# Last tiles in a pipeline, finished output scaled ahead of the last adds, and one gather of 144 fetched row by row by the sync engine

**Trace summary.** How to read it: one execution, slowest core, us unless ns; L and a number is a source line. 1 busy time by engine, 2 the same in 40 slices (tenths; PEclk the granted TensorE clock), 3 DMA queues, 4 the chain that set the end, 5 groups by cost and what they waited for, 6 DMA issues and landing times.

```text
span 2101.7 us, 43018 instructions
## 1 busy us (share of the span) xinstructions
PE 1868.0 (89%) x11181; PEld 1140.9 (54%) x11181; DVE 1379.8 (66%) x4732; ACT 610.1 (29%) x1405; POOL 1534.3 (73%) x1646
## 2 busy tenths in 40 slices
PE   7888998989989988988979898989998998998997
PEld 4454454455445445544545565556555665565564
DVE  6677777777777777777745555665655565555555
ACT  5143324323333333333322222222222222222222
POOL 3777777777777777777647777777777777777775
PEclk9899999999999999999968999999989899899998
DMA  6333333333333333333322222222222222222223
GB/s 192 92 98 94 93 94 100 94 92 93 97 96 93 94 96 98 93 94 94 84 80 70 71 70 70 71 71 71 70 70 71 70 71 70 71 71 70 70 71 84
DMA packets 141855, 179.46 MB, mean 85 GB/s; under 512 B 60517, under 2 KB 99941, under 8 KB 141450
## 3 DMA queue, kind: packets, MB, share of 16 engines
q0 software_dynamic: 77376, 132.16, 23.5%
q1 hardware_dynamic: 63162, 41.80, 7.5%
q10 hardware_dynamic: 1168, 3.64, 0.5%
HBM read 169.39 MB, written 7.95 MB: 84 GB/s over the span
## 4 chain that ended last, share of the span: by engine, by line
issue 21%; DMA 18%; POOL 18%; PE 16%; DVE 15%; DVEq 2%; SPq 2%; POOLq 1%; ACT 0%
POOL rows L562 18%; DMA rows<-h_rows,idx 17%; DVE prod L1011 8%; PE ps L702 4%; DVE prod L1007 4%; PE ps L708 3%; PE ps L717 2%; PE ps L672 2%; PE ps L907 1%; DMA edge_in<-in_edge 1%; DVEq L1020 1%; PE ps L698 1%; PE ps L911 1%; PE ps L893 1%; PE ps L897 1%
## 5 line engine op out<-in xcount | busy, mean ns | idle before, releaser
L562 POOL DMA_INDIRECT rows<-h_rows,idx x1612 | 1528.1, 948 | 551.6 <-issue 427.4
L576 ACT ACTIVATE hidden<-ps 128x128 f32<-128x128 f32 (+1 forms) x808 | 244.8, 329 | 1267.7 <-PE ps L673 506.9
L1007 DVE TENSOR_TENSOR prod<-ps,rows 128x256 f32<-128x256 f32 x806 | 338.5, 420 | 362.5 <-DMA rows<-h_rows,idx 151.8
L1011 DVE TENSOR_TENSOR prod<-ps,rows 128x288 f32<-128x288 f32 (+1 forms) x1612 | 573.3, 397 | 0.0
L717 PE MATMUL ps<-sel,part 128*128 128x96 f32 (+2 forms) x2828 | 399.6, 272 | 74.6 <-DVE acc L1024 65.7
L717 PEld LDWEIGHTS ps<-sel,part 128*128 128x128 f32 (+2 forms) x2828 | 346.4, 180 | 185.3 <-ACT part L583 98.5
L702 PE MATMUL ps<-weights,hidden 128*128 128x192 f32 x1612 | 412.2, 384 | 29.4 <-DVE prod L1011 26.2
L702 PEld LDWEIGHTS ps<-weights,hidden 128*128 128x128 f32 x1612 | 284.1, 210 | 168.7 <-ACT hidden L576 84.5
L708 PE MATMUL ps<-prod,whot 128*32 128x416 f32 (+1 forms) x3232 | 362.3, 523 | 0.2 <-issue 0.2
L1024 DVE TENSOR_TENSOR acc<-acc,ps 128x256 f32 (+1 forms) x404 | 155.6, 385 | 249.4 <-issue 211.1
L698 PE MATMUL ps<-weights,hidden 64*128 64x224 f32 x1612 | 270.5, 413 | 18.9 <-DVE prod L1011 15.4
(11 more groups left out here) (162 smaller groups left out, 999.2 us busy)
## 6 DMA issues: line engine op xcount, KB each, us to landing
edge_in<-in_edge SPq DMA_DIRECT2D x101, 256.0 KB
rows<-h_rows,idx POOLq DMA_INDIRECT x1612
edge_in<-in_edge SPq DMA_DIRECT2D x202, 20.0 KB
h_rows<-h_out SPq DMA_DIRECT2D x46, 80.0 KB, 1.6
idx<-in_src SPq DMA_DIRECT2D x202, 4.0 KB
h_rows<-base SPq DMA_DIRECT2D x5, 400.0 KB, 6.8
attr<-in_attr ACTq DMA_DIRECT2D x1, 1616.0 KB, 11.2
out<-acc SPq DMA_DIRECT2D x4, 400.0 KB, 3.8
```

What stands on the lines that cost most here:

```text
L562: pool.indirect_dma_start(out=rows[:, q, h], out_offset=None, in_=h_dram[l][0:n_nodes], in_offset=bass.IndirectOffsetOnAxis(ap=idx[:, par, ...
L576: act.activation(hidden[:, q * wide:(q + 1) * wide], hid_ps[:, q * wide:(q + 1) * wide], ACT.Silu, scale=scale).then_inc(e.hidden, 1)
L1007: dve.tensor_tensor(prod[:, q, :, 0:2 * S].rearrange("p h (k c) -> p h k c", k=2), w[:, :, 0:2 * S].rearrange("p h (k c) -> p h k c", k=2) ...
L1011: ins_ = dve.tensor_tensor(prod[:, q, h, 2 * S:layer.pn].rearrange("p (k i c) -> p k i c", k=layer.k, i=3), spread(w[:, h, 2 * S:layer.wn] ...
```

**Old kernel.**

- time, median of 3 (us): 2103.27 (2102.72 to 2106.68)
- the profiled execution (us): 2103.47, span 2101.7
- busy: PE, DVE, POOL, ACT (us): 1868.0 (89%), 1379.8 (66%), 1534.3 (73%), 610.1 (29%)
- gathers (L562): 1612, 948 ns each, 551.6 us idle before them
- chain that ended last: issue 21%, DMA 18%, POOL 18%, PE 16%, DVE 15%

**Reference program.**

```python
    hid = silu(edge_scalars @ fc_w1 * _inv(R))
    w1, w2, w3, w4, w5 = jnp.split(hid @ fc_w2 * _inv(FC_HID), [64, 128, 160, 192], axis=-1)
    es, ev = h_s[edge_src], h_v[edge_src]
    m_s1 = w1 * es * e0
...
    agg_s = jax.ops.segment_sum(mid_s, edge_dst, num_segments=n) * inv_nn
    agg_v = jax.ops.segment_sum(mid_v, edge_dst, num_segments=n) * inv_nn
    o_s = agg_s @ lin2_ws * a * _inv(S_MID)
...
x = _layernorm(x + layer0(x, ...))
x = _layernorm(x + layer1(x, ...))
```

**Change tried.** In each layer one gather of every 18 iterations (the second half of the last group of the 18th) is left out on GpSimd. In its place the sync engine reads the 128 indices into registers, four at a time, and issues one DMA per row, 8 rows in each of 16 iterations, into a buffer of its own; in the 18th iteration it copies the buffer into the row buffer, and GpSimd's gather of the first half follows that copy. The loop of GpSimd is unrolled 18 times, that of the sync engine in the second layer entirely. Behind the loop of each layer the sums of the first late tile are issued in three parts between the last blocks; between the layers the first late tile runs ahead of the second in the order of VectorE and ScalarE, and the stores of early tiles go out five at a time from another buffer, after the last block was summed. In the second layer the early tiles' deviation is taken before the last but one add, and VectorE's share of them is scaled between the last two adds; each late tile is normalized by itself.

```diff
+FAR = 18
+FAR_ROWS = 8
...
+    n_far = max(0, n_iter - 4) // FAR
+    late_pair = bool(ahead and n_late == 2)
...
+        g_rows = flat_prod[:, early * 96:early * 96 + NB * D].rearrange("p (t c) -> p t c", t=NB)
...
+                far_fetch(i, 0)
                 for q in range(Q):
                     hold(sp, e.rows[q], 32 * i)
+            def far_list(k):
+                c = k % 2 * P
+                sp.dma_start(far_idx[:, c:c + P],
+                             ins["src"][FAR * (k + 1)][:, 2 * Q - 1:2 * Q].rearrange("p o -> o p"),
+                             allow_slow_non_contiguous=True).then_inc(far_listed, 16)
+
+            def far_fetch(i, part):
+                k, j = divmod(i - 1, FAR)
+                if k >= n_far:
+                    return
+                if j == FAR - 1 and part == 0:
+                    return
+                if j == FAR - 1:
+                    hold(sp, e.far[k], 16 * P)
+                    hold(sp, e.prod, i * Q)
+                    sp.dma_start(rows[:, Q - 1, 1], far_rows[:]).then_inc(e.far_copied, 16)
+                    return
+                if j == 0 and part == 0:
+                    hold(sp, e.rows[Q - 1], 32 * i)
+                    hold(sp, far_listed, 16 * (l * n_far + k + 1))
+                    if k + 1 < n_far:
+                        far_list(k + 1)
+                for p in range(FAR_ROWS * j + 4 * part, min(FAR_ROWS * j + FAR_ROWS, P), 8):
+                    c = k % 2 * P + p
+                    _, nodes4 = nc.values_load_multi_w_load_instructions(
+                        far_idx[0:1, c:c + 4], engines=[mybir.EngineType.SP], min_val=0, max_val=n_nodes - 1)
+                    for m, node in enumerate(nodes4):
+                        sp.dma_start(far_rows[p + m:p + m + 1], h_dram[l][bass.ds(node, 1)]).then_inc(e.far[k], 16)
...
+                if n_far:
+                    far_list(0)
...
+                    far_fetch(i, 1)
             else:
-                body(1, 0)
-                with sp.Fori(2, n_iter - 2, 2) as i:
-                    body(i, 1)
-                    body(i + 1, 0)
+                for i in range(1, n_iter - 1):
+                    body(i, (i + 1) % 2)
+                    far_fetch(i, 1)
...
-            def body(i, par):
+            def body(i, par, far=None):
                 hold(pool, e.index[par], 8 * i + 16 - 8 * par)
                 for q in groups(i):
                     hold(pool, e.prod, i * Q + q - Q + 1)
-                    for h in range(2):
+                    whole = far is None or q < Q - 1
+                    if not whole:
+                        hold(pool, e.far_copied, far)
+                    for h in range(2 if whole else 1):
                         pool.indirect_dma_start(
                             out=rows[:, q, h], out_offset=None, in_=h_dram[l][0:n_nodes],
                             in_offset=bass.IndirectOffsetOnAxis(ap=idx[:, par, 2 * q + h:2 * q + h + 1], axis=0),
-                        ).then_inc(e.rows[q], 16)
-
-            looped2(pool, n_iter, body)
+                        ).then_inc(e.rows[q], 16 if whole else 32)
+
+            body(0, 0)
+            if n_far:
+                with pool.Fori(0, n_far) as k:
+                    for j in range(FAR):
+                        body(k * FAR + (j + 1), (j + 1) % 2, far=k * 16 + 16 if j == FAR - 1 else None)
+            if n_iter - 3 > 1 + FAR * n_far:
+                with pool.Fori(1 + FAR * n_far, n_iter - 3, 2) as i:
+                    body(i, 1)
+                    body(i + 1, 0)
+            for i in range(1 + FAR * n_far + (n_iter - 3 - FAR * n_far) // 2 * 2, n_iter):
+                body(i, i % 2)
...
-            act.activation(tiny[:], zero[:], ACT.Sqrt if l else ACT.Sigmoid).then_inc(table_asked, 1)
+            if l == 0:
+                act.activation(tiny[:], zero[:], ACT.Sigmoid).then_inc(table_asked, 1)
+            elif early:
+                act.wait_ge(n2_var, early)
+                act.activation(std2[:, 0, 0:early], stat2[:, 0:early, 1], ACT.Sqrt, bias=eps[:]).then_inc(n2_std, 1)
...
+            if late_pair:
+                gate(early, own_cell(early))
+                general_gates()
+                root(early, early)
+                act.activation(tiny[:], zero[:], ACT.Sigmoid).then_inc(table_asked, 1)
+                gate(early + 1, own_cell(early + 1))
+                turned_copied(early)
+                root(early + 1, early + 1)
+                rows_out(early)
+                turned_copied(early + 1)
+                rows_out(early + 1)
...
+                ahead_ps = late_in(0)[0] if l == 0 else late_sums(early)
                 if ahead:
                     pe.wait_ge(e.added, ahead_blocks)
-                    if l == 0:
-                        node_in(pe, early, *late_in(0))
-                    else:
+                    if l == 1:
                         wait(pe, n2_read, early)
-                        node_sums(pe, 1, early, late_sums(early))
+                    node_sums(pe, l, early, ahead_ps, (0,))
                     left += 1
                 block_placed(n_pairs - 2, 0)
                 block_sums(n_pairs - 1, 1)
+                if ahead:
+                    node_sums(pe, l, early, ahead_ps, (1,))
                 block_placed(n_pairs - 1, 1)
+                if ahead:
+                    node_sums(pe, l, early, ahead_ps, (2,))
+                    if l == 0:
+                        x_turned(pe, early, late_in(0)[1])
...
+                if l == 1:
+                    deviation2(dve, std2[:, 0, 0:early], n2_std)
+                add(n_pairs - 2)
+                if l == 1:
+                    scalings2(dve)
+                add(n_pairs - 1)
                 if ahead and l == 0:
                     scaled_in(dve, early, late_in(0)[0], own_cell(early), n1_xrow).then_inc(n1_scaled, 1)
-                add(n_pairs - 2)
                 if ahead and l == 1:
                     node_rows(dve, early, late_sums(early), link)
+                    late_row(dve, early)
...
+            if late_pair:
+                if general:
+                    scale_late(early)
+                    scale_late(early + 1)
+                residual(early)
+                norm(early)
+                if not general:
+                    scale_late(early + 1)
+                turned_copied(early)
+                residual(early + 1)
+                norm(early + 1)
+                turned_copied(early + 1)
+                based_late(early)
+                based_late(early + 1)
...
+        def late_row(dve, t):
+
+            m = rows_of(t)
+            dve.wait_ge(n2_late_std, t - early + 1)
+            dve.reciprocal(std2[0:m, 1, t:t + 1], std2[0:m, 0, t:t + 1]).then_inc(n2_late, 1)
+            dve.wait_ge(n2_late, t - early + 1)
+            dve.tensor_scalar(result[t][0:m], result[t][0:m], stat2[0:m, t, 0:1], std2[0:m, 1, t:t + 1],
+                              ALU.subtract, ALU.mult).then_inc(n2_out_late, 1)
...
+            hold(sp, n0_stored, 16 * n_steps)
...
-            for t in range(early):
-                hold(sp, g_out, t + 1)
-                sp.dma_start(h_dram[1][bass.ds(aside + t * P, P)], loop_cell(t).h).then_inc(g_stored[t % 2], 16)
+            hold(sp, edge[0].zsum, n_pairs)
+            for t in range(0, early, NB):
+                k = min(NB, early - t)
+                hold(sp, g_out, t + k)
+                d = h_dram[1][bass.ds(aside + t * P, k * P)].rearrange("(t p) c -> p t c", p=P)
+                sp.dma_start(d, g_rows[:, 0:k]).then_inc(g_stored, 16)
             for t in range(early, n_rows):
                 hold(sp, n1_out_act, t - early + 1)
                 sp.dma_start(h_dram[1][t * P:t * P + rows_of(t)], own_cell(t).h).then_inc(late_stored, 16)
+            hold(sp, g_stored, 16 * -(-early // NB))
+            hold(sp, late_stored, 16 * n_late)
...
+            if early:
+                act.wait_ge(g2_var, 1)
+                act.activation(std2[:, 3, 0:early], stat2[:, 0:early, 1], ACT.Sqrt, bias=eps[:]).then_inc(g2_std, 1)
+                act.wait_ge(n2_norm, 2)
+                for t in by_act:
+                    act.activation(result[t], result[t], ACT.Identity, bias=std2[:, 2, t:t + 1],
+                                   scale=std2[:, 1, t:t + 1]).then_inc(n2_out_act, 1)
+            for t in range(early, n_rows):
+                m = rows_of(t)
+                act.wait_ge(n2_late_var, t - early + 1)
+                act.activation(std2[0:m, 0, t:t + 1], stat2[0:m, t, 1:2], ACT.Sqrt, bias=eps[0:m]).then_inc(n2_late_std, 1)
...
```

More of the change, by code:

```diff
@@ L291, in gnn_kernel @@
         cells_cleared = sem("cells_cleared")
+        far_listed = sem("far_listed")
         n1_tile = sem("n1_tile")
@@ L314, in gnn_kernel @@
         g_out = sem("g_out")
-        g_stored = [sem(f"g_stored{p}") for p in range(2)]
+        g_stored = sem("g_stored")
         zero_ready = sem("zero_ready")
@@ L324, in gnn_kernel @@
         n2_norm = sem("n2_norm")
```

(124 more changed lines are left out.)

29 lines of the change are left out of this document (11 added, 18 removed).

**Predicted.** The prediction took GpSimd's gathers to bound both edge loops. Ten gathers fewer (12.5 us) plus the late tiles' gain (2 us) made 14.5 us, 2103.3 - 14.5 = 2088.8 us; it predicted 2089 us, between 2082 and 2097.

**After the run.** Change in run time: +5.0%.

The changed kernel takes 2211.1 us (median; 2199.5 to 2226.2) against 2105.0 us of the kernel before on the same chip, 4 executions each: 1.050 times as long, 95% interval 1.047 to 1.053. The forecast was 2089 us.

A forecast was written before the change was run, and what follows sets the result against it.

The forecast's parts named there:

- GpSimd's gathers set the pace, 1.25 us each: Both loops over the edges: GpSimd bounds them, 0.95 us work plus 0.3 us issue per gather, 10.0 us per iteration.
- The sync engine has about 8 of 10 us to do per iteration; it fits: Sync engine, edge loops: 8 row transfers estimated at 4.7 us, with index reads and old loads about 8 us.
- The strongest way to slower: Edge loops: 0.85 us per row transfer, iteration about 10.2 us, late features, +32 us less 14.5, 2121 us; slower overall 0.09.
- What follows the gathers has 1.2 us to spare per iteration, so ten gathers fewer are worth 12.5 us: Edge loops: later work must catch up 0.07 us per iteration and has 1.2; 10 x 1.25 = 12.5 us gained.
- The copy has about 6 us before GpSimd needs it: Edge loops: the copy of fetched rows into the row buffer has about 6 us before GpSimd needs it.
- The late tiles gain 2 us, scaling ahead gains nothing: Between layers: earlier first late tile, less two table loads of 1.28 us, gains 2 us; at the end, scaling ahead: 0.

**Why the prediction was wrong.**

The main cause of the 5.0%: half of the row transfers stand in the sync engine's program between its wait for the gathered rows and the next load of edge features, and hold that load up by about 3 us in 160 of the 202 iterations. TensorE stands without features, 143 us longer than before in all, and runs part of the time after such stops at its lower clock; VectorE and GpSimd wait in turn. The changed kernel took 1.0501 times the time before; with these transfers moved behind the feature load, and all of them still made, it took 1.0006 times. With a delay of this kind alone (register reads in the same places, not one row transferred) it took 1.0278 times. Without the delay and without any row it took 0.9947 times with GpSimd's loop as before, and 0.9985 times with that loop unrolled 18 times, as it is in the kernel with the delay.

- *GpSimd's gathers set the pace, 1.25 us each.* Right for the kernel before: there VectorE waited 95.8 us in 80 iterations for gathered rows. In the changed kernel it waited 14.6 us in as long a stretch, and GpSimd stopped for VectorE's products, up to 4.3 us at a time.
- *The sync engine has about 8 of 10 us to do per iteration; it fits.* This is the step that failed. The sum came out: in one cycle from feature load to feature load (1591.06 to 1601.12 us) the engine worked 4.0 us up to the end of the first four rows and 3.8 us from the index load on, 7.8 us, and waited 2.3 us for rows. Luck had a part in it: the eight transfers took 3.0 us where 4.7 was estimated, and their index reads 3.4 us, about what was set down for reads and old loads together. What was not asked is where in the cycle the work stands, and what it does to the feature load has no term in the sum. In the kernel before the feature load came 0.4 to 1.0 us behind the index load that follows the wait for rows, TensorE already waited 30.1 us in 80 iterations for features, and 3.3 us of reads and transfers went into exactly that place. The engine's spare time lay ahead of its wait for rows: with all eight rows there, the kernel took the time of before. The Trainium skill states on the page DMA: Bandwidth & Descriptors, section "Anatomy of one DMA — SWDGE (gpsimd) path", that a DMA's semaphore wait happens on the sequencer that issues it, ahead of dispatch. The trace agrees for the sync engine: it issued nothing in the 2.3 us of the wait for rows (1595.05 to 1597.36 us), and then the index load, the four row transfers and the feature load in the order of the program.
- *The strongest way to slower: each row occupies the engine for 0.85 us, features come late, 2121 us.* Late features were named rightly, but tied to the engine's total, and priced at 0.2 us an iteration. That condition did not come about: a transfer took 0.38 us of the engine, 0.83 us only together with its index read, which the prediction had counted apart, and the total still fitted. The loss was 106.1 us, 0.66 us for each of the 160 iterations.
- *The size.* A stop costs TensorE more than its own length. After a stop of 3.6 us TensorE needed 1.65 us for four products that take 0.92 us at its upper level, and the mean granted clock over the execution fell from 0.93 to 0.89. In all TensorE's first product waited 143 us longer for features than before, and the kernel took 106 us longer. The Trainium skill describes this on the page TensorE: Matmul & The Clock Gate, section "HAM oscillation — how this bites in real kernels", as waits for DMA that throttle the array again and again. The trace agrees, with the lower level behind the wait of 3.6 us and 1465 matmuls in 300 us at a mean clock of 0.85 against 1569 at 0.90. What the clock alone adds was not measured apart.
- *What follows the gathers has 1.2 us to spare per iteration, so ten gathers fewer are worth 12.5 us.* Not seen either. With rows, copies and list out of the features' way and GpSimd's loop written out, the kernel took 0.9968 times the time before (0.9952 to 0.9983); with no row fetch at all, 0.9947 (0.9928 to 0.9966). In the trace of the kernel with the loop written out, ten gathers of 1.25 us are gone from GpSimd, but its stops are 14.5 us longer than in the kernel before. The 1.2 us are a mean, and one that leaves TensorE out: in the same 80 iterations of the kernel before VectorE also waited 74.1 us, in 59 waits of up to 2.1 us, for TensorE's weights. At the four stops that were looked at, TensorE was busy 8.9 to 9.0 of the last 9 us before GpSimd went on, and a stretch at the lower clock and the sums of an early tile lay in the 25 us before. Which of the two takes the gain, and whether the row traffic has a part in it, was not tried.
- *The copy has about 6 us before GpSimd needs it.* Not always. In the changed kernel GpSimd waited 9.6 us for the copy, in 5 of the 10 cases, 2.7 us at the longest; this is a small part of the 106 us.
- *The late tiles gain 2 us, scaling ahead gains nothing.* Too small. Without the row fetch the rest of the change gained 0.3 to 0.7%, in which the sync engine's written-out loop of the second layer may have a part; the trace shows 2.9 us less between the layers and 3.0 us less at the end. In the changed kernel's own trace these are 1.5 and 1.0 us.

Open: why the kernels with the long loop of GpSimd and the row fetch stay near 1.001 while the one without a loop reaches 0.997. Where the time goes the traces show: with all transfers and copies behind the features, the first gather behind each turn of the long loop, right after a copy, started 11.6 us late in the eight cases together, and not late at the two exits of the loop, one per layer, or with the loop written out. The long loop alone, with no row fetched and no copy, measured 0.9985 (0.9969 to 1.0001), and its trace has no late gather at the loop's turns. So the lateness comes where a copy and a turn meet; why was not tried.

**What to carry to other kernels.**

Before work is given to an engine that "has time", look where in its program the idle time lies: work ahead of a wait can go into the time of the wait, work behind it holds up whatever is issued next. Here four of eight transfers per iteration cost 5% behind the wait, and with all eight ahead of it the kernel took the time of before. And a mean slack of 12% is not slack in every iteration: ten gathers fewer on the engine that set the pace brought no gain here that shows, and TensorE, whose products VectorE waits for as well, was busy without much pause where GpSimd stopped.

**What the runs showed of the hardware.**

In the changed kernel four index reads into the sync engine's registers took 1.7 us (1587.72 to 1589.44 us, next to the transfers they feed), somewhat more than the four transfers themselves (1.50 us, 0.38 each). A row fetched by register address cost 0.83 us of the engine's time with its read. The prediction had taken 0.59 us, the distance between two stores with a register address in the kernel before, for the transfer without the read.
